# Second stage of a decoder layer: exponentials of two score banks taken in one pass

### What does this kernel compute?

```python
x = x + _L0_attn_ref(_layernorm(x), ...)          # first stage
# cross attention, 16 heads of 64
lat = layernorm(latents, ln_l_w, ln_l_b)
ctx = layernorm(context, ln_c_w, ln_c_b)
attn = jnp.einsum('bhnd,bhsd->bhns', q, k) * scale
attn = jnp.clip(attn, -11.0, 11.0)
attn = jax.nn.softmax(attn, axis=-1)
out = jnp.einsum('bhns,bhsd->bhnd', attn, v)
return out @ Wo + bo
# then x + layernorm(x) @ sign(weight).T
```

### What was edited?

Batches 0 and 1, and batches 2 and 3, get one activation each, over both banks (2 x 308 = 616 columns). It waits for the second score of the pair, and raises `s_ev` by 2 when it is done. What waits for `s_ev`, on TensorE and VectorE, is as before.

```diff
-                    def exp_part(q, u, bs):
-                        for b in bs:
-                            act.wait_ge(s_mm, GB * u + b + 1)
-                            act.activation(e[:, q % 2, b, :], PS[:, P_S + b % 2, 0:QC], ACT.Exp, scale=SCALE)\
-                               .then_inc(s_ev, 1)
+                    def exp_part(q, u, pair):
+
+                        act.wait_ge(s_mm, GB * u + 2 * pair + 2)
+                        act.activation(e[:, q % 2, 2 * pair:2 * pair + 2, :], PS[:, P_S:P_S + 2, 0:QC], ACT.Exp, scale=SCALE)\
+                           .then_inc(s_ev, 2)
...
-                            exp_part(q, u, (0, 1))
+                            exp_part(q, u, 0)
...
-                            exp_part(q, u, (2, 3))
+                            exp_part(q, u, 1)
```

### What did one profiled run look like?

One profiled execution on the slowest core, in us unless ns is written; L12 is line 12 of the kernel. 1 busy time (PEld: TensorE's weight loads), 2 busy tenths in 40 slices (PEclk: granted clock), 3 DMA queues, 4 the chain that ended last, 5 costly groups with the idle time before them and its releaser, 6 DMA issues.

```text
span 1388.7 us, 46833 instructions
## 1 busy us (share of the span) xinstructions
PE 1346.1 (97%) x18189; PEld 1146.5 (83%) x18189; DVE 1031.5 (74%) x2486; ACT 1026.9 (74%) x2066; POOL 439.9 (32%) x334
## 2 busy tenths in 40 slices
PE   8999999999999999999789999999999999999995
PEld 7778788877788878787578988988988988988984
DVE  5877777777777777777666777777777777777763
ACT  6777777777777777777467777777777777777773
POOL 2222222222222222222333334344334344334321
PEclk9999999999999999999989999999999999999998
DMA  9300000000000000000011110111110111110110
GB/s 235 86 3 0 0 0 0 0 0 0 0 0 0 0 0 0 0 0 1 2 32 32 38 38 24 44 38 39 37 38 24 44 38 39 37 38 24 44 39 22
DMA packets 35586, 35.95 MB, mean 26 GB/s; under 512 B 3739, under 2 KB 24155, under 8 KB 35547
## 3 DMA queue, kind: packets, MB, share of 16 engines
q1 hardware_dynamic: 35387, 35.37, 9.0%
q10 hardware_dynamic: 160, 0.03, 0.0%
HBM read 11.01 MB, written 4.19 MB: 11 GB/s over the span
## 4 chain that ended last, share of the span: by engine, by line
PE 47%; issue 1%; DVE 1%; ACT 1%; POOL 0%; POOLq 0%; ACTq 0%
PE PS L1045 10%; PE PS L1046 9%; PE PS L1047 9%; PE PS L1137 9%; PE PS L1128 8%; PE PS L1067 2%; PE PS L1097 1%; PE PS L1098 1%; PE PS L1075 0%; ACT b_e L1255 0%; DVE b_sums L1396 0%; POOL b_e L1023 0%; ACT b_g_hi L1236 0%; ACT b_pt L1236 0%; DVE b_e L1394 0%
## 5 line engine op out<-in xcount | busy, mean ns | idle before, releaser
L733 POOL TENSOR_TENSOR a_fq<-a_e_q,a_r_q 128x512 f32<-128x512 f32 x128 | 164.7, 1287 | 471.4 <-ACT a_e_q L609 471.4
L1023 POOL TENSOR_TENSOR b_e<-b_e,b_rsum 128x1232 f32<-128x1232 f32 x64 | 144.1, 2251 | 428.5 <-DVE b_rsum L1401 428.5
L606 ACT ACTIVATE a_r_q<-PS 128x512 f32<-128x512 f32 x128 | 76.7, 599 | 153.1 <-PE PS L351 153.1
L771 DVE TENSOR_TENSOR a_am<-PS,causal 128x512 f32<-128x512 f32 x256 | 164.4, 684 | 28.1 <-PE PS L423 28.1
L1236 ACT ACTIVATE b_pt<-PS 77x512 f32<-77x512 f32 x256 | 137.8, 590 | 41.0 <-PE PS L1128 40.4
L789 DVE TENSOR_TENSOR a_ot_lo<-PS,a_ot_hi 128x512 fp32r<-128x512 f32 x128 | 88.5, 692 | 98.1 <-ACT a_ot_hi L628 98.1
L431 PEld LDWEIGHTS PS<-a_v,a_am 64*64 64x64 f32 x6144 | 118.9, 134 | 47.6 <-issue 47.6
L431 PE MATMUL PS<-a_v,a_am 64*64 64x65 f32 x6144 | 142.9, 222 | 6.2 <-DVE a_on L784 2.9
L1379 DVE TENSOR_TENSOR b_g_lo<-PS,b_g_hi 128x308 fp32r<-128x308 f32 x256 | 112.5, 476 | 44.1 <-ACT b_g_hi L1236 43.4
L1386 DVE TENSOR_TENSOR b_ot_lo<-PS,b_ot_hi 128x512 fp32r<-128x512 f32 x128 | 82.4, 685 | 80.8 <-ACT b_ot_hi L1236 80.8
L1128 PE MATMUL PS<-ident,b_e 128*77 128x128 f32 x1024 | 133.2, 273 | 0.6 <-ACT b_pt L1236 0.6
(11 more groups left out here) (198 smaller groups left out, 3563.3 us busy)
## 6 DMA issues: line engine op xcount, KB each, us to landing
b_v<-b_v_rows SPq DMA_DIRECT2D x64, 154.0 KB
b_v<-b_v_rows SPq DMA_DIRECT2D x32, 104.0 KB
b_v<-b_v_rows SPq DMA_DIRECT2D x32, 102.0 KB
CX<-in_ctx SPq DMA_DIRECT2D x1, 2464.0 KB
out_x<-X SPq DMA_DIRECT2D x16, 128.0 KB, 1.8
out_x<-X SPq DMA_DIRECT2D x32, 64.0 KB, 2.1
b_v<-b_v_rows SPq DMA_DIRECT2D x32, 52.0 KB
b_v<-b_v_rows SPq DMA_DIRECT2D x32, 50.0 KB
```

The costliest lines, as they stand in the source:

```text
L733: pool.tensor_tensor(fq[:, p % 2], e_q[:], r_q[:], ALU.add).then_inc(fq_done, 1)
L771: dve.tensor_tensor(am[:, p % 2, j].rearrange("k (c e) s -> k c e s", e=2), PS[:, B_A + j, :].rearrange("k (c e s) -> k c e s", e=2, s=S), ...
L1023: pool.tensor_tensor(rows, rows, rsum[:].broadcast_to([128, GB * QH, C]), ALU.mult)\
```

### How fast was the old version?

| | |
|---|---|
| median of 3 runs | 1392.16 us (1391.04 to 1392.52) |
| the profiled execution's own time | 1390.72 us |
| its span | 1388.7 us |
| TensorE matmuls busy | 1346.1 us (97%) |
| TensorE weight loads busy | 1146.5 us (83%) |
| VectorE busy | 1031.5 us (74%) |
| ScalarE busy | 1026.9 us (74%) |
| GpSimd busy | 439.9 us (32%) |
| granted clock of TensorE, mean | 0.992 |

### What did the forecast say?

TensorE was taken to bound the second stage; quarter losses of 0.2 + 0.35 + 0.2 + 0.5 = 1.25 us a group, 16 groups, made 20 us, less a little: 1410 us, between 1401 and 1417; slower 91%, same 5%, faster 4%.

### Faster or slower?

Slower: a run takes 1.7% more time than it did.

| | before | after |
|---|---|---|
| median | 1391.6 us (4 runs, 1390.63 to 1392.52) | 1416.45 us (4 runs, 1414.5 to 1419.91) |
| the profiled execution's own time | 1390.72 us | 1419.91 us |
| its span | 1388.7 us | 1418.2 us |
| TensorE matmuls busy, 800 to 1350 us | 550.00 us | 544.53 us |
| TensorE weight loads busy, 800 to 1350 us | 494.57 us | 477.73 us |

The kernel became slower by 1.7%, some 25 us: the ratio is 1.0174, with a 95% interval of 1.0159 to 1.019. The forecast was 1410 us, between 1401 and 1417, so the time lies just inside its upper end.

A forecast was written before the change was run, and what follows sets the result against it.

The forecast's parts named there:

- That TensorE sets the end: Second stage: TensorE runs with gaps of 0.2 us at most, so ScalarE's busy time does not count, only when it hands banks back.
- The saving by joining: ScalarE, each pair of exponentials: one pass saves 0.1 us, 128 times, off the path.
- The length of the pass: ScalarE: one pass of 616 columns takes about 0.68 us, against 0.79 us for the two separate passes.
- the later return of bank 0: Ahead of score 2: the pass waits for score 1, so TensorE newly waits about 0.2 us in each of 64 units.
- the second pair costs again in the fourth quarter: Batches 2 and 3: later evictions delay the third transpose group from 1110.45 to near 1110.9, 0.5 us late in all.
- it costs 0.15 us in the second quarter: Second quarter: a short step at the third transposes too, bringing that quarter's loss to perhaps 0.35 us.
- hand-offs quicker than I assume: Final sum: a little is taken off the 20 us for quicker hand-offs, giving 1410 us.
- the sum, 1.25 us a group: Second stage: the four quarters lose 0.2 + 0.35 + 0.2 + 0.5 us a group, 20 us in 16 groups.
- The way to the other side: Bank 0 is back before score 2 needs it and ScalarE's 0.1 us comes off later waits: 1390 us; faster 4%.
- Delay of the start alone: Experiments' rival, first pass of a pair: waiting for the second score makes nearly all the cost, 1412 to 1417 us; no chance given.
- A cost of each joined pass wherever it stands: Experiments' rival, either pair: each joined pass costs much the same, so one pair alone gives 1404 us; no chance given.

### Why was the prediction right, and where it was too small?

The main cause: the score of batch 2 (score 2) goes into the PSUM bank of the score of batch 0 (bank 0), and one pass over both banks gives bank 0 back only after score 1 has come and all 616 columns are read. From the end of score 1 to the weight load of score 2 the other products of TensorE leave 0.55 us; the hand-over, the pass and the hand-back take 0.12 + 0.69 + 0.11 us. The load comes 0.37 us late, and the stream of matmuls loses 0.34 us, in three of the four quarters of a group of batches and 0.22 in the other, 1.24 us. With 0.19 us ahead of later transposes that is 1.43 us a group, 23 us in 16 groups. With only this first pair joined the kernel took 1412.3 us, 21.4 above the kernel before; with only the second pair joined 1394.95, 4.1 above.

- That TensorE sets the end, so that ScalarE's saved time is worth nothing, held. ScalarE was busy 34.5 us less, and the kernel took 25 us more. The saving by joining was put at 0.1 us a pair, 128 times, 13 us; against two separate passes that start equally late (ScalarE busy 1000.5 us) the joined ones (992.4 us) save 8 us. The other 26 us go with the late start, after which two passes follow each other faster.
- The length of the pass, worked out from passes of 308 and 512 columns as 0.68 us, was measured at 0.685. The Trainium skill, "ScalarE: Activation LUTs", section "What ACT_TABLE_LOAD costs", gives an activation with immediate scale and bias 186 ns and 0.833 ns a column, and says that neighbours overlap by about 93 ns. The trace agrees on the slope and the overlap: 428 and 685 ns for 308 and 616 columns are 0.834 ns a column, and with two passes that both waited for the second score a pair took 0.75 us, 0.10 less than twice 425 ns. The fixed part that is left is 171 ns and not 186, so the measured pass is 14 ns shorter than the 699 ns that the page's figures give.
- That the later return of bank 0 makes a new wait ahead of score 2 in all 64 units was right in kind. Its size failed: "about 0.2 us" was 0.34 in three quarters of four. The prediction let the pass begin at 1107.6, 0.06 us after score 1's end, and score 2 start near 1108.4, about 0.1 us after the pass. The trace shows 0.12 us from score 1's end to the pass and 0.11 from its end to the weight load; and it is the load that waits, which was due 0.14 us ahead of the matmul from which the prediction counted. This term is 1.24 us a group where the prediction had 0.8: 7 us in 16 groups.
- That the second pair costs again in the fourth quarter, 0.5 us in all there, held as a sum, 0.34 + 0.19 = 0.53 us, though it had been 0.2 + 0.3. It is the late start of the second pair that does it: with two separate passes that start as late, the third transposes came as late. That it costs 0.15 us in the second quarter did not: from its first to its third transposes are 1.57 us in both kernels. There the work that stands between them already took TensorE 0.2 us more than in the fourth quarter (1.57 against 1.37 us), which covers the later evictions.
- Taking 2 us off the sum "for hand-offs quicker than I assume" was the wrong way round: they were slower.
- That the sum, 1.25 us a group, came near the measured 1.43 is in part luck: 0.44 us too little ahead of score 2 was offset by 0.15 and 0.11 us too much in the second and the fourth quarter. Of the 6.4 us from 1410 to 1416.45, some 3 are what the terms left out in 16 groups, 2 the deduction, and about 2 lie outside the second stage's count.
- The way to the other side, a pass so short that bank 0 is back in time, needed 0.37 us less from score 1's end to the load. With two passes that both wait for the second score, bank 0 is read in 0.43 us in place of 0.69, and the kernel took 1399.23 us, still 8.4 above the kernel before.

The rivals fell by the runs. Delay of the start alone: two separate passes that both wait for the second score cost 8.4 us of the 25. A cost of each joined pass wherever it stands: 21.4 us with only the first pair joined against 4.1 with only the second. And with both pairs joined but 1.4 us of output products moved between score 1 and score 2 in two quarters of four, the kernel took 1404.55 us, 13.7 above the kernel before instead of 24.9: 11 us came back, where two times 0.34 us in 16 groups are 11. The trace places the gain in these two quarters; the same move without joined passes was not run.

The Trainium skill, "Perfetto Trace Analysis", section "Optimizing Scalar/DVE Operations", says that grouping operations can help throughput if the engine is saturated, and that where ScalarE or VectorE are not saturated but hold others up, "breaking up instructions may allow work to be completed sooner". The changed kernel is such a case, and the times agree: ScalarE is busy 70% of its span, TensorE waits for it, and breaking the joined passes up takes some 17 us off if both halves still wait for the second score (1399.23 us) and 25 us if they do not.

Still open are about 2 us of the 25, which the second stage's count (23 us) leaves over. In three kernels with joined passes the second stage began 0.8 to 1.3 us later than before, so a part may lie in the first stage.

### What carries over to other kernels?

Before two small passes over two buffers are joined, look at who needs the first buffer back: the joined pass starts with the last producer and returns everything at its end, and what counts is whether the bottleneck has that much other work in between (here 0.55 us against 0.12 + 0.69 + 0.11). Where no score waited behind the joined pass, it cost 4.1 us in place of 21.4, and still gained nothing. When such a wait is priced, take both hand-overs from rows in which an engine really waits, and count to the weight load, which stands ahead of its matmul, and not to the matmul. Less busy time on an engine need not come from the edit that was meant to save it: here most of it came from the later start.

### What did the runs show of the hardware?

- ScalarE read two neighbouring PSUM banks in one pass at about the rate of one bank: 0.834 ns a column from 308 to 616 columns (428 and 685 ns), where passes inside one bank, exponentials of 308 and copies of 512 columns (428 and 595 ns), give 0.82. Worked out from these, an estimate, a step for the second bank would be some 5 ns.
- Two separate passes of 308 columns took 0.79 and 0.85 us where TensorE finished the second score meanwhile, and 0.75 us where both scores were ready, 0.10 us less than twice the 425 ns of one.
- From the end of a score on TensorE to a waiting ScalarE pass were 0.12 us (1127.57 to 1127.69), from the end of the pass to the waiting weight load 0.11 us (1128.38 to 1128.49). The first matmul after such a wait is recorded with 0.38 us and the next begins 0.22 us behind it, where the stream has 0.30 and 0.14.
- With TensorE pausing in each unit, the granted clock from 800 to 1350 us stayed at 1.00, its upper level of 2.4 GHz, before and after. The pauses, some 0.3 us each, cost their own length and no clock. In the first stage of one execution TensorE was busy for 1.95 of 5 us, and in the next 5 us the granted clock was 0.50.
